# Second aggregation of a graph layer: sources gathered once per edge tile, and summed with the one-hot matrix as the stationary operand

## The chip, the cores and the metric

The kernel runs as one program on one core of a Trainium2 chip. The metric is the device time of one execution in microseconds (us), as the median of several. A profile of one execution stands beside the times. Its engines are PE (TensorE matmuls; PEld are its weight loads), DVE (VectorE), ACT (ScalarE), POOL (GpSimd) and SP (SyncE, which only issues DMAs and counts semaphores).

## The reference, cut to what matters

The whole reference has four layers (graph attention, routed feed-forward, mean aggregation, routed feed-forward), each after a layer norm and added to its input. The change touches the third layer, and the lists of edges that the first phase makes for it. There are 3125 nodes with 512 features, in 25 tiles of 128 nodes, and 50000 edges, sorted by their target `dst`.

```python
def _L1_gnn_ref(x, edge_index, W_l, W_r, b):
    src, dst = edge_index[0], edge_index[1]
    n = x.shape[0]
    msg = x[src]
    agg = segment_sum(msg, dst, num_segments=n)
    deg = segment_sum(ones((src.shape[0],)), dst, num_segments=n)
    mean = agg / maximum(deg, 1.0)[:, None]
    h = mean @ W_l + b + x @ W_r
    return h * sigmoid(h)

x = x + _L1_gnn_ref(_layernorm(x), edge_index, L1_gnn_W_l, L1_gnn_W_r, L1_gnn_b)
```

## The kernel before

**Work lists.** The edges are cut into 392 tiles (`NET`) of 128 edges. The targets are cut into 25 blocks of 128 nodes. Since the edges are sorted, an edge tile mostly lies in one target block; where a block ends inside a tile, the tile is worked on twice. So there are `NIT1` = 392 + 24 = 416 items, pairs of a tile and a block. `phase_first` makes for every item the 128 source rows (`K.src1`, a column of indices), the negated target within the block (`K.nrel1`) and the block (`K.blk1`). It fetches the edge words for the items with indirect DMAs, between work on the first layer.

**The aggregation, `phase_mean`.** Everything is written out item by item, without loops on the chip. For an item n:

- POOL gathers 128 rows of 512 floats (256 KB) of the normed table into a slot of the ring `G` (`MR` = 20 slots), with an indirect DMA (L1143). It waits until the item 20 places earlier has been summed.
- ACT makes the 128x128 one-hot matrix `oh` of edge against target with two activations, `far` (L1163) and `oh` (L1168), in rings of 4 and 8.
- PE multiplies (L1192). `G` is the stationary operand: four matmuls of 128x128, one for each quarter of the features, with `oh` moving, so the sum stands in PSUM with the features on the partitions. Each 32-bit matmul shows as two weight loads and two matmuls in the profile, so an item has 8 of each. PE first waits for the one-hot (`ready`), the gather (`got`) and a free PSUM bank of four (`MB` = 4, semaphore `added`).
- DVE adds the bank to the block's place in `acc` (L1232). The block comes from a register that it loads per item (L1226).

Between the items, at fixed places in every 16 (`own_tile`), PE also computes x @ W_r + b for the 25 node tiles: it transposes a tile loaded by SP (`turn`, L1200, after item 2 of the 16), ACT copies it (L1180), PE multiplies it by W_r (`product`, L1208, after item 12), and DVE adds the bias and writes `own` (L1236). SP loads the tiles ahead (L1152), and at the end the weights W_l of the next phase (L1153).

**The next phase, `phase_sage`.** For each of the 25 node tiles, `acc` has the features on the partitions and is used as the stationary operand as it is, with W_l moving (L1972, four matmuls of 512 columns, into a ring of four banks `psH`). DVE multiplies by the degree factor and adds `own` (L2004), ACT takes the sigmoid (L1937), DVE makes the new x and its norm statistics (L2019 to L2025), and some steps later a tile is normed (L2014), transposed by PE (L1979, `psN`), and multiplied by the router's weights (L1964). The order is written out by hand over `STEPS` steps.

## Time and profile before

| | us |
|---|---|
| median of 3 runs | 2657.59 |
| lowest and highest | 2653.9, 2662.48 |
| the profiled execution, its own time | 2635.4 |
| its span from first to last instruction | 2633.6 |
| of it `phase_mean`, 1131.6 to 1776.8 | 645.2 |
| of it `phase_sage`, 1776.8 to 1914.1 | 137.3 |

The rest of the span (the first layer, the first feed-forward before 1131.6 and the last one after 1914.1) is nearly untouched. PE is busy for 79% of the whole span, but that mixes stages with different limits. The stage of the aggregation is to be read by itself: which engine waits for which, how long a wait is, and how regularly it comes back.

### The profile page before, as it was taken

To read this page: it belongs to the slowest core of one execution; us is meant where nothing else is said; L and a number is where in the kernel's file an instruction comes from. 1 tells how busy PE (TensorE), PEld (TensorE's weight loads), DVE (VectorE), ACT (ScalarE), POOL (GpSimd) and SP (SyncE) were. 2 spreads that over 40 slices of the span, in tenths; PEclk is the share of its full clock that TensorE was granted. 3 is DMA by queue.
4 is the path that set the end of the run, shared out by engine and by line. 5 is a ranking of instruction groups with operands and counts; after the bars stand their busy time and mean duration, and the time that the engine had idled before them with its cause. 6 is when DMAs were issued, how large, how long until landed. Compare 5 with 4: busy or idle time off the path is not lost. (4 is left out here: it accounts for less than half of the span.)

```text
span 2633.6 us, 38663 instructions
## 1 busy us (share of the span) xinstructions
PE 2083.8 (79%) x11222; PEld 1536.3 (58%) x11222; DVE 1419.2 (54%) x3015; ACT 996.3 (38%) x3215; POOL 1053.6 (40%) x1073
## 2 busy tenths in 40 slices
PE   6937777777778635247888788889889999999998
PEld 4725555555556223146767677675644788888634
DVE  6626778777878852444444444457675222222343
ACT  2314666666667412434444444443400111111100
POOL 1155666666662404256666666640000211111231
PEclk9968999999999767669999999999899999999999
DMA  4666777777772734766666666749531899999752
GB/s 142 118 197 179 209 210 213 215 212 211 214 209 75 273 122 89 194 219 191 184 187 181 189 184 182 203 130 327 197 123 37 278 368 364 366 359 374 237 205 94
DMA packets 278042, 543.81 MB, mean 206 GB/s; under 512 B 44001, under 2 KB 122049, under 8 KB 277677
## 3 DMA queue, kind: packets, MB, share of 16 engines
q0 software_dynamic: 82592, 268.48, 36.1%
q1 hardware_dynamic: 177219, 240.65, 27.3%
q10 hardware_dynamic: 18058, 32.64, 3.7%
q8 instruction: 76, 1.25, 0.2%
q14 instruction: 97, 0.79, 0.1%
HBM read 455.87 MB, written 86.57 MB: 206 GB/s over the span
## 5 line engine op out<-in xcount | busy, mean ns | idle before, releaser
L1192 PE MATMUL g_psA<-g_oh,g_G 128*128 128x128 f32 x3328 | 424.1, 285 | 179.7 <-DVE acc L1232 91.5
L837 POOL DMA_INDIRECT g_G<-tab,src_of_item x440 | 447.0, 1016 | 253.8 <-issue 118.7
L1192 PEld LDWEIGHTS g_psA<-g_oh,g_G 128*128 128x128 f32 x3328 | 402.7, 199 | 211.2 <-issue 202.6
L903 PE MATMUL g_psA<-g_G,g_oh 128*128 128x261 f32 x1760 | 455.3, 404 | 73.7 <-issue 39.9
L1143 POOL DMA_INDIRECT g_G<-tab,src_of_tile x416 | 393.1, 945 | 278.3 <-PE g_psA L1192 105.3
L1232 DVE TENSOR_TENSOR acc<-acc,g_psA 128x512 f32 x416 | 285.7, 687 | 332.1 <-PE g_psA L1192 219.5
L960 ACT ACTIVATE g_G<-g_G 128x64 f32<-128x64 f32 x1760 | 425.5, 336 | 2.2 <-issue 2.1
L903 PEld LDWEIGHTS g_psA<-g_G,g_oh 128*128 128x128 f32 x1760 | 326.1, 195 | 149.3 <-issue 54.9
L1168 ACT ACTIVATE g_oh<-g_far,ones 128x128 f32<-128x128 f32 x416 | 164.0, 394 | 313.1 <-PE g_psA L1192 254.0
L2344 PE MATMUL mo_bank<-mo_xT,mo_w 128*128 128x128 f32 x2304 | 269.1, 275 | 0.3 <-issue 0.3
L2344 PEld LDWEIGHTS mo_bank<-mo_xT,mo_w 128*128 128x128 f32 x2304 | 263.0, 192 | 1.0 <-issue 1.0
L2247 POOL DMA_INDIRECT mo_g<-tab,mo_slot x72 | 68.1, 945 | 456.1 <-PE mo_bank L2334 326.8
L2271 PE MATMUL mo_bank<-own,s 128*128 128x512 f32 (+1 forms) x448 | 177.9, 556 | 5.7 <-issue 3.5
L1066 DVE TENSOR_TENSOR acc<-acc,g_psA 128x522 f32 x220 | 152.9, 695 | 51.0 <-PE g_psA L903 37.4
L2547 DVE TENSOR_TENSOR mo_sg<-mo_sg,mo_bank 128x256 f32<-128x256 f32 x72 | 30.3, 421 | 267.4 <-ACT mo_sg L2387 267.4
L1163 ACT ACTIVATE g_far<-iota,negrel_of_tile 128x128 f32<-128x128 f32 x416 | 160.8, 387 | 2.5 <-PEq L129 2.5
L1052 DVE TENSOR_TENSOR g_G<-g_G 128x512 f32<-128x512 f32 x220 | 150.6, 684 | 0.5 <-ACT g_G L951 0.5
L2271 PEld LDWEIGHTS mo_bank<-own,s 128*128 128x128 f32 x448 | 81.0, 193 | 97.8 <-issue 97.7
L2354 PE MATMUL mo_bank<-mo_w,mo_hT 128*128 128x512 f32 x288 | 135.4, 593 | 0.0
L2371 ACT ACTIVATE mo_ssg<-mo_bank 128x512 f32<-128x512 f32 (+1 forms) x28 | 15.4, 551 | 263.2 <-PE mo_bank L2271 230.9
L2387 ACT ACTIVATE mo_sg<-mo_bank 128x256 f32<-128x256 f32 x72 | 27.6, 383 | 215.4 <-PE mo_bank L2344 215.4
L2284 PE MATMUL mo_bank<-s,mo_shT 128*128 128x512 f32 x200 | 94.2, 630 | 12.7 <-issue 6.3
(416 smaller groups left out, 2498.1 us busy)
## 6 DMA issues: line engine op xcount, KB each, us to landing
mo_w<-in_L_ffn_w SPq DMA_DIRECT2D x216, 512.0 KB
ys<-mo_y ACTq DMA_DIRECT2D x72, 256.0 KB
g_ot<-reld SPq DMA_DIRECT2D x26, 512.0 KB
ys<-sg_zeros SPq DMA_DIRECT2D x24, 512.0 KB, 4.7
g_G<-tab,src_of_item POOLq DMA_INDIRECT x440
g_pen<-pend SPq DMA_DIRECT2D x208, 32.0 KB
g_G<-tab,src_of_tile POOLq DMA_INDIRECT x416
tab<-fi_row SPq DMA_DIRECT2D x25, 261.0 KB, 2.9
```

Of the source, the lines that this page charges most:

```text
L837: q.indirect_dma_start(G[:, j % RING, :], None, tab0, bass.IndirectOffsetOnAxis(K.src[:, j:j + 1], 0)).then_inc(gs[g % 3], 16)
L903: ins = tens.matmul(psA[u][:, f, 0:HW], oh[:, n % OR, h, :], G[:, r + h, f * HW:(f + 1) * HW], start=(h == 0), stop=(h == SUP - 1))
L960: ins = sc.activation(x, x, ACT.Copy, scale=G[:, r, hd * HC + HD:(hd + 1) * HC])
L1052: vv.tensor_tensor(x, x, w.unsqueeze(3).to_broadcast([P, SUP, HV, HD]), ALU.mult).then_inc(ready, 1)
L1066: vv.tensor_tensor(a1, a1, psA[u][:, :, 0:HW], ALU.add).then_inc(added, 1)
L1143: g.indirect_dma_start(G[:, n % MR, :], None, table, bass.IndirectOffsetOnAxis(K.src1[:, n:n + 1], 0)).then_inc(got[n % MR], 16)
L1163: sc.activation(far[:, n % MT, :], K.iota[:], ACT.Abs, bias=K.nrel1[:, n:n + 1]).then_inc(apart, 1)
L1168: sc.activation(oh[:, n % MO, :], far[:, n % MT, :], ACT.Relu, bias=K.ones[:, 0:1], scale=-1.0).then_inc(ready, 1)
L1192: ins = tens.matmul(psA[n % MB][:, cols], G[:, n % MR, cols], oh[:, n % MO, :], start=True, stop=True)
L1232: vv.tensor_tensor(a1, a1, psA[n % MB][:], ALU.add).then_inc(added, 1)
L2271: ins = nc.tensor.matmul(o[c % 2][:, 0:w_], s13[:, i, kt, f * P:(f + 1) * P], xnT[:, tiles[0]:tiles[-1] + 1, kt * P:(kt + 1) * P], start=( ...
L2344: ins = tens.matmul(eH[um][:, c * P:(c + 1) * P], w13[:, qm, kt, c * P:(c + 1) * P], xT[:, um, kt, :], start=(kt == 0), stop=(kt == KT - 1))
```

## The change

**In `phase_first`**, the source rows are now listed per tile (392) and not per item. They come with one plain DMA on ACT's queue in place of four indirect ones. A new list `K.til1` holds for each item its tile's number plus one; it is made with one more iota on POOL and two small operations on DVE. The big lists of the first layer are freed before the aggregation.

**In `phase_mean`**, POOL gathers each tile once: 392 gathers in place of 416. The ring has 32 slots. Gather j waits until item j - 8 is summed, because up to 24 items more than tiles can have passed. SP waits for each gather in turn and counts them in one semaphore `landed`, and its own loads of node tiles stand between these waits. PE loads the item's tile number into a register one item ahead (`home`) and waits for `landed` against it. It then does a single matmul (L1219 of the changed kernel): the one-hot is stationary and the 512 columns of `G` move, so the sum has the nodes on the partitions. The W_r and the bias lie in buffers that are later used for other weights. SP issues the loads of W_l after the last gather has landed.

**In `phase_sage`**, `acc` now has the nodes on the partitions, so each tile is transposed first (four PE transposes into `psT`, an ACT copy to `xT`), and its product follows one step later. `psH` has two banks and no longer four. All later steps stand one place further back, and `STEPS` grows from 32 to 33.

On PE in `phase_mean`, from one `turn` to the next (16 items; the rows count the matmuls as they are written, before they are split in two). Before:

```order
L1200 MATMUL g_psU<-ident,g_xr 128x128 x4
L1192 MATMUL g_psA<-g_oh,g_G 128x128 x40
L1208 MATMUL g_psP<-g_wr,g_xrT 128x512 x4
L1192 MATMUL g_psA<-g_oh,g_G 128x128 x24
L1200 MATMUL g_psU<-ident,g_xr 128x128 x4
```

After, two items and the product between them (`tile_of_item` is the list `K.til1`; ISA are register operations; `s` is the buffer in which W_r now lies):

```order
L1213 TENSOR_LOAD tile_of_item
L1213 ISA x2
L1219 ISA
L1219 MATMUL g_psA<-g_G,g_oh 128x512
L1235 MATMUL g_psP<-s 128x512 x4
L1213 TENSOR_LOAD tile_of_item
L1213 ISA x2
L1219 ISA
L1219 MATMUL g_psA<-g_G,g_oh 128x512
```

Four matmuls of 128 columns per item have become one of 512, behind one register load and three register operations.

On PE in `phase_sage`, at the step where the normed tiles begin. Before (`psN` is the transpose of the normed tile, `psG` the router's product):

```order
L1972 MATMUL sg_psH<-s,acc 128x512 x4
L1979 MATMUL sg_psN<-ident,sg_xn 128x128 x4
L1964 MATMUL sg_psG<-sg_gT,own 128x64 x4
L1972 MATMUL sg_psH<-s,acc 128x512 x4
L1979 MATMUL sg_psN<-ident,sg_xn 128x128 x4
```

After:

```order
L2012 MATMUL sg_psT<-ident,acc 128x128 x4
L2019 MATMUL sg_psH<-s,sg_xT 128x512 x4
L2026 MATMUL sg_psN<-ident,sg_xn 128x128 x4
L2012 MATMUL sg_psT<-ident,acc 128x128 x4
L2019 MATMUL sg_psH<-s,sg_xT 128x512 x4
L2026 MATMUL sg_psN<-ident,sg_xn 128x128 x4
L2003 MATMUL sg_psG<-sg_gT,own 128x64 x4
```

Four transposes stand ahead of every product, and that product is the one of the tile before.

The core of the diff:

```diff
-        K.src1 = sb("src_of_tile", [P, NIT1], I32)
+        K.src1 = sb("src_of_tile", [P, NET], I32)
+        K.til1 = sb("tile_of_item", [1, NIT1], I32)
...
             for q in range(LQ):
-                for j, t in enumerate((esrc, edst[1])):
-                    g.indirect_dma_start(di1[:, q, j, :], None, t.rearrange("s (h e) -> (s h) e", h=SUP),
-                                         bass.IndirectOffsetOnAxis(cnti1[:, q:q + 1], 0)).then_inc(got1, 16)
+                g.indirect_dma_start(di1[:, q, :], None, edst[1].rearrange("s (h e) -> (s h) e", h=SUP),
+                                     bass.IndirectOffsetOnAxis(cnti1[:, q:q + 1], 0)).then_inc(got1, 16)
...
+            c.dma_start(si1[:], esrc.rearrange("s (h e) -> (s h) e", h=SUP)
+                        .rearrange("(q p) e -> p q e", q=LQ)).then_inc(srcl, 16)
...
+                    ch(vv.tensor_tensor(tilf[:], irow[:], psY[0:1, 0:NIT1], ALU.subtract))
                     vv.tensor_copy(K.blk1[:], psY[0:1, 0:NIT1]).then_inc(blkread1, 1)
+                    vv.tensor_copy(K.til1[:], tilf[:])
...
-MR = 20
+MR = 32
...
-            for n in range(NIT1):
-                wait(g, summed, n - MR + 1)
-                g.indirect_dma_start(G[:, n % MR, :], None, table,
-                                     bass.IndirectOffsetOnAxis(K.src1[:, n:n + 1], 0)).then_inc(got[n % MR], 16)
+            for j in range(NET):
+                wait(g, summed, j - MR + NX + 1)
+                g.indirect_dma_start(G[:, (j + 1) % MR, :], None, table,
+                                     bass.IndirectOffsetOnAxis(K.src1[:, j:j + 1], 0)).then_inc(got[j % MR], 16)
...
-            for i in range(NT):
+            def own_load(i):
                 wait(s, turned, i - 1)
                 s.dma_start(xr[:, i % 2, :], table[i * P:(i + 1) * P, :]).then_inc(xl[i % 2], 16)
+            own_load(0)
+            own_load(1)
+            for j in range(NET):
+                s.wait_ge(got[j % MR], (j // MR) * 16 + 16)
+                s.sem_inc(landed, 1)
+                i, r = divmod(j - 10, OWN_AT)
+                if r == 0 and 0 <= i < NT - 2:
+                    own_load(i + 2)
...
-            def item(n):
+            def home(n):
+                return t.value_load(K.til1[0:1, n:n + 1], min_val=1, max_val=NET)
+            def item(n, tile1):
                 t.wait_ge(ready, n + 1)
-                t.wait_ge(got[n % MR], (n // MR) * 16 + 16)
+                t.wait_ge(landed, tile1)
                 wait(t, added, n - MB + 1)
-                for kt in range(KT):
-                    cols = slice(kt * P, (kt + 1) * P)
-                    ins = tens.matmul(psA[n % MB][:, cols], G[:, n % MR, cols], oh[:, n % MO, :], start=True, stop=True)
-                ins.then_inc(summed, 1)
+                tens.matmul(psA[n % MB][:], oh[:, n % MO, :], G[:, ds(tile1 % MR, 1), :].rearrange("p o d -> p (o d)"),
+                            start=True, stop=True).then_inc(summed, 1)
...
+            at = home(0)
             for n in range(NIT1):
-                item(n)
+                ahead = home(n + 1) if n + 1 < NIT1 else None
+                item(n, at)
+                at = ahead
...
             for n in range(STEPS):
+                u = n % 2
                 if n < NT:
-                    wait(t, hs, n - SH + 1)
+                    wait(t, cop, n - 1)
                     for kt in range(KT):
-                        ins = tens.matmul(psH[n % SH][:], acc[:, n, kt * P:(kt + 1) * P], w[:, kt, :],
+                        ins = tens.transpose(psT[u][:, kt * P:(kt + 1) * P], acc[:, n, kt * P:(kt + 1) * P], K.ident[:])
+                    ins.then_inc(turned, 1)
+                m = n - 1
+                if 0 <= m < NT:
+                    t.wait_ge(cop, m + 1)
+                    wait(t, hs, m - 1)
+                    for kt in range(KT):
+                        ins = tens.matmul(psH[m % 2][:], xT[:, m % 2, kt, :], w[:, kt, :],
                                           start=(kt == 0), stop=(kt == KT - 1))
                     ins.then_inc(prod, 1)
```

## Rows read from the trace of the kernel before

**Rows 1.** Busy time per engine, clock, DMA share, GB/s: aggregation; next phase

```profile
core 0: us, PE busy (x) PEld busy (x) DVE busy (x) ACT busy (x) POOL busy (x), PEclk, DMA share, GB/s
1131.60:1776.80 645.20, 519.11 (x3629) 448.71 (x3629) 309.66 (x442) 279.05 (x857) 393.14 (x417) 0.95 0.64 184
...
1776.80:1886.30 109.50, 109.50 (x412) 60.58 (x412) 84.15 (x206) 41.80 (x72) 0.92 (x1) 1.00 0.84 293
1886.30:1914.10 27.80, 18.48 (x92) 17.94 (x92) 12.25 (x51) 12.42 (x23) 0.00 (x0) 0.57 0.23 86
```

**Rows 2.** Waits in the aggregation: us in total, times, longest

```profile
ACT g_oh L1168 <- PE g_psA L1192: 254.0, 171, 3.6
DVE acc L1232 <- PE g_psA L1192: 219.5, 130, 3.0
...
PE g_psA L1192 <- DVE acc L1232: 91.5, 69, 3.2
```

**Rows 3.** Timeline from 1429 us: start, length, instructions, idle before

```profile
1430.43 4.14 PE L1192 MATMUL g_psA<-g_oh,g_G 128*128 128x128 f32 x32 [1.60 <-DVE acc L1232]
...
1435.51 0.69 DVE L1232 TENSOR_TENSOR acc<-acc,g_psA 128x512 f32 x1 [2.22 <-PE g_psA L1192]
...
1436.35 0.96 PE L1192 MATMUL g_psA<-g_oh,g_G 128*128 128x128 f32 x3 [1.78 <-DVE acc L1232]
```

**Rows 4.** Timeline from 1439 us, around a product

```profile
1439.84 3.60 PE L1208 MATMUL g_psP<-g_wr,g_xrT 128*128 128x512 f32 x8
1440.27 0.19 PEld L1208 LDWEIGHTS g_psP<-g_wr,g_xrT 128*128 128x128 f32 x1 [0.24 <-issue]
...
1443.27 3.96 PE L1192 MATMUL g_psA<-g_oh,g_G 128*128 128x128 f32 x34
...
1444.54 0.69 DVE L1232 TENSOR_TENSOR acc<-acc,g_psA 128x512 f32 x1 [1.53 <-PE g_psA L1192]
```

**Rows 5.** Timeline at the stage's start, POOL and PE

```profile
1132.36 1.02 POOL L1143 DMA_INDIRECT g_G<-tab,src_of_tile  x1 [44.72 <-POOLq L129]
...
1136.22 0.95 POOL L1143 DMA_INDIRECT g_G<-tab,src_of_tile  x1 [0.30 <-issue]
1137.47 0.95 POOL L1143 DMA_INDIRECT g_G<-tab,src_of_tile  x1 [0.30 <-issue]
...
1140.46 1.41 PE L1192 MATMUL g_psA<-g_oh,g_G 128*128 128x128 f32 x5 [64.01 <-DMA g_G<-tab,src_of_tile]
```

**Rows 6.** DMA issues: KB each, median us to landing

```profile
s<-in_L_ffn_sw SPq DMA_DIRECT2D x3, 1024.0 KB, 7.6
...
e_g<-tab,ew_ix POOLq DMA_INDIRECT x16, 4.1
```

**Rows 7.** Register loads of PE (first layer): count, ns min/median/max

```profile
L850 PEldq TENSOR_LOAD <-blk_of_item x220: 293/298/700, 151.9 to 833.5; - x110
L850 PEldq FUSED_REGOPS  x220: 151/151/707, 152.5 to 833.9; - x110
```

**Rows 8.** Timeline of the next phase: first product, and a transpose between products

```profile
1777.16 27.73 PE L1972 MATMUL sg_psH<-s,acc 128*128 128x512 f32 x64
...
1780.90 0.75 DVE L2004 SCALAR_TENSOR_TENSOR sg_h<-sg_psH,rdeg,own 128x512 f32<-128x512 f32 x1 [4.01 <-PE sg_psH L1972]
...
1804.73 0.60 PE L1979 MATMUL sg_psN<-ident,sg_xn 128*128 128x128 f32 x4
...
1805.17 3.60 PE L1972 MATMUL sg_psH<-s,acc 128*128 128x512 f32 x8
...
1805.37 0.60 ACT L1940 ACTIVATE own<-sg_psN 128x512 f32<-128x512 f32 x1 [1.89 <-PE sg_psN L1979]
```

**Rows 9.** Timeline of the first layer, PE and DVE from 700 us

```profile
703.51 0.25 PE L853 MATMUL g_psD<-a,g_ot 128*128 x4
703.61 2.01 PE L903 MATMUL g_psA<-g_G,g_oh 128*128 128x261 f32 x8
...
705.24 0.56 DVE L988 TENSOR_REDUCE g_z<-g_psD 128x128 f32<-128x384 f32 x1 [3.90 <-PE g_psD L853]
```

More of the change, by code:

```diff
@@ L1866, in phase_sage @@
         eps = p.sb("eps", [P, 1])
[L1867 removed]
+        psT = [p.ps(f"psT{u}", [P, D]) for u in range(2)]
+        psH = [p.ps(f"psH{u}", [P, D]) for u in range(2)]
         psN = [p.ps(f"psN{u}", [P, D]) for u in range(2)]
```

79 lines of the change are left out of this document (49 added, 30 removed).

## The prediction

> **What bounds the kernel now.** I read the busy times by stage first, then the totals of the waits inside the stage of the aggregation, and then a few microseconds of its timeline.
>
> The stage lasts 645.2 us, and no engine fills it: PE is busy for 519, POOL for 393, DVE for 310, ACT for 279 us, and the DMA engines for 0.64 of it [rows 1]. The reader is to see that the largest waits go round in a ring. ACT waits for PE for 254 us, DVE waits for PE for 219.5 us, and PE waits for DVE for 91.5 us [rows 2].
>
> The timeline shows the ring. PE starts an item at 1430.43 us, and the merged row holds 32 matmuls, which are four items. The addition of the first of them starts only at 1435.51 us, after DVE has idled for 2.22 us. It takes 0.69 us, and PE starts its next item at 1436.35 us [rows 3]. So the first item's sum was seen 5.08 us after its start, though its 8 matmuls need some 0.9 us (34 in 3.96 us, with the last one's length, [rows 4], so 0.11 us each). There are four banks, so four items go round in 5.92 us, 1.48 us each. That times 416 is 616 us; with 8.1 us of start (1132.36 to 1140.46 [rows 5]) and some longer stalls it makes the stage's 645. The bound is this latency, divided by four banks, not PE's work.
>
> The latency isn't always there. After a product, an item that starts at 1443.27 us is added at 1444.54 us, 1.27 us later [rows 4]. What delays the other sums, no row says. I come back to it, since it decides the result.
>
> **The aggregation, gathers.** POOL's issues stand 1.25 us apart when nothing holds them (1136.22 to 1137.47, with 0.95 us busy and 0.30 us between [rows 5]). 391 such steps after the first issue, 1132.36 + 391 x 1.25 = 1621.1 us, is when the last of 392 gathers can be issued. Per item this is 392/416 x 1.25 = 1.18 us. This is below the 1.48 us of the ring, and is the next bound if the ring gets faster. The DMA engines moved 184 GB/s in this stage and 293 in the next at a share of 0.84 [rows 1]; at the new pace it would be about 184 x 645/500 = 237, so I don't take them as a bound.
>
> **The aggregation, PE.** An item is now one 32-bit matmul of 512 columns. The product shows its price: 8 matmuls from 1439.84 us, and the next instruction's start at 1443.27, so 3.43/8 = 0.43 us each, and an item has two: 0.86 us, against 0.9 us now. The weight load of 0.19 us lies beside the running matmul [rows 4]. For 16 items it is 13.8 us, plus the product's 3.4 and four transposes at 0.44 us (1804.73 to 1805.17 [rows 8]), 17.7 us. POOL needs 16 x 1.18 = 18.9 us for the same. So PE fits under POOL by 6%. The register load costs 0.30 + 0.15 us on PE's sequencer [rows 7], with waits and register operations about 0.8 us. It runs ahead by one item beside the array, and so is put at nothing; without that cover it would be up to 0.8 us per item.
>
> The Trainium skill speaks against that cover: the page "TensorE: Matmul & The Clock Gate", Part 3, says that a weight load overlaps a running matmul only in another row group, and its section on LDWEIGHTS gives 128/1.2 = 107 ns for 128 columns. By that rule an item would take 2 x (0.43 + 0.11) = 1.08 us and 16 items with the rest about 22 us, more than POOL's 18.9. In the product's rows the matmuls stand 0.43 us apart with their loads inside, so the trace doesn't agree; it becomes a rival below.
>
> **The aggregation, the ring of banks.** One-hot, ring and addition are unchanged. With a time L from an item's start to its addition, four banks let an item pass every (L + 0.84)/4 us, 0.84 being an addition with what follows it (1435.51 to 1436.35 [rows 3]). It falls below POOL's 1.18 us when L is under 3.9 us. The two ends for L are 1.27 us [rows 4] and 5.08 us [rows 3]. I take the low end. First, where matmuls are 512 columns wide, the sum is seen at once: the first product of the next phase starts at 1777.16 us, takes 3.43 us of starts, and DVE reads it at 1780.90 us [rows 8]. Second, the same shape in this very stage came just before the prompt case. Third, PE handles 4 instructions per item in place of 16. Against it speaks the first layer, where matmuls of 261 columns follow small ones: the small ones start at 703.51 us and take 0.25 us, and DVE, idle for 3.90 us, sees them at 705.24 us [rows 9]. So lateness isn't bound to the short matmuls alone, though 1.5 us of it would do no harm here.
>
> **The end and the start.** The ring is longer, but gather j waits for item j - 8. At the start this leaves 8 tiles in flight or in stock, about 10 us at 1.25. A gather takes about 4.1 us to land (the nearest kind with a time [rows 6]), and the product holds PE for 3.4 us, so it is just enough; I allow 6 us for stalls (0 to 15). The SP relay is one wait and one count per gather, small beside 1.25 us. Its loads of node tiles wait for a `turn` that is done before those gathers are issued. At the end W_l's megabyte is now issued after the last landing: 1621.1 + 4.1 + 0.4 + 7.6 [rows 6] = 1633.2, whereas the last item needs 0.86 + 0.69 us after that landing and is covered. With 1 us for the barrier and 6 for stalls the stage ends at 1640 and not at 1776.8: **137 us less**.
>
> **The next phase.** PE is busy for all of 109.5 us up to 1886.3 [rows 1], so what it gets more is paid in full: 25 x 0.44 = 11 us. The copy of 0.60 us on ACT [rows 8] lies beside the 3.4 us of the previous product, except for the first tile (about 1 us with its transposes). The normed tiles come one step later, some 2 us at the end, where PE runs at the lower clock (0.57 [rows 1]). Two banks `psH` for four leave DVE 3.4 us plus the transposes to fetch a product; DVE is busy 84 of 109.5 us, so between 0 and 6 us are lost at the group ends. Together **+14 us** (11 to 20).
>
> **The first phase.** Four indirect DMAs less, one plain one, some operations of 0.2 us: -1 to +1 us, I take 0.
>
> **The sum.** The profiled execution took 2635.4 us, 1.8 more than its span; the median of the runs is 22 us above it. -137 + 14 = -123 us, so 2512 for a profiled execution and 2657.6 - 123 = **2535 us** for the median. With stalls of 0 to 15 us, -1 to +1 in the first phase and 11 to 20 in the next it is 2525 to 2552.
>
> **Rivals.**
> A, the forecast: L falls below 3.9 us and POOL's gathers set the pace. 2525 to 2552 us.
> B, the sums still come late, but less so, or the register path on PE isn't hidden. L = 4.5 gives (4.5 + 0.84)/4 = 1.34 us per item, 0.16 more than 1.18 over 416 items: +66 us, 2601. The range of this case is 2552 to 2640. For it speaks the first layer [rows 9], where PE loads registers too.
> C, the other side: the lateness doesn't depend on the matmuls' shape. The ring stays at 1.48 us per item, the gathers saved give nothing since POOL isn't the bound, the next phase costs 14 us more and the late load of W_l up to 7. That is 2658 + 14 to 21 = 2672 to 2679. It decides from the L at which the stage loses less than 14 us: (L + 0.84)/4 x 416 = 602, so L above 4.95 us. For it: that nothing in the rows explains the lateness. Against: rows 4 and 8.
> D, the one-hot's weight load isn't hidden. An item is 2 x (0.43 + 0.19) = 1.24 us by the row's 0.19, 16 of them with the product and the transposes are 23.7 us, 1.48 per item, and the total about 2535 + 0.3 x 416 = 2660, no change. By the skill's 107 ns it would be 1.37 per item, +79, about 2614 (an estimate from its page). Rows 4 speak against it.
> That the change doesn't do what it says I exclude: the order on PE has one matmul per item.
>
> **Chances.** A 0.56, B 0.22, C 0.15, D 0.07 (of which 0.03 between B and no change). A measurement tells about 0.3%, 8 us. Faster: A, B and a little of D, 0.79; the same 0.05; slower 0.16. The range holds A and B and ends at 2640; its low end is 2522, for stalls of nothing and a gate tail that costs nothing.
>
> **What would show it.** The stage of the aggregation about 508 us, POOL's issues 1.25 us apart nearly throughout with few waits for PE, and DVE's additions about 1.3 us after the item's start. PE's matmuls of this line 0.43 us apart within an item. W_l issued some 12 us before the stage ends. The next phase about 151 us, PE full to its router tail. If instead additions come in groups of three or four after 4 to 5 us, B or C holds. If PE is full in the stage and POOL waits for it, D or the register path. The prediction is wrong in its main term if L doesn't fall below 3.9 us.

## The result and the profile after

The changed kernel takes 2651.15 us (median of 20 runs), the kernel before, on the same chips, 2660.03 us (20 runs). The ratio is 0.9964, with a 95% interval of 0.9951 to 0.9978: 9 us faster. The forecast was 2535 us with a range that ended at 2640. So the sign was right, and the main term, the aggregation, was wrong by some 125 us.

The busy times by stage, as in [rows 1]. First the aggregation, then the next phase in its two parts:

```profile
core 0: us, PE busy (x) PEld busy (x) DVE busy (x) ACT busy (x) POOL busy (x), PEclk, DMA share, GB/s
...
1146.20:1779.40 633.20, 526.12 (x1132) 210.40 (x1132) 309.38 (x442) 291.85 (x857) 370.65 (x392) 0.91 0.61 178
...
1779.90:1886.30 106.40, 106.27 (x444) 61.84 (x445) 72.86 (x175) 46.91 (x83) 0.96 (x1) 0.98 0.81 282
...
1900.00:1928.10 28.10, 21.24 (x105) 20.40 (x103) 12.99 (x52) 13.14 (x24) 0.00 (x0) 0.57 0.22 85
```

The aggregation lasts 633.2 us in place of the 645.2 of [rows 1]; about 508 was forecast. The next phase lasts 148.2 us, its end still at clock 0.57. PE has a third of its matmuls and is still busy for 526 us.

The profiled execution of after, span 2651.5 us, is longer than that of before, 2633.6. 12 of the 18 us lie in the first layer's aggregation, whose code is the same: 718 us there, 730 here. This goes by the chip and not by the kernel. The eight kernels of this study that were profiled on chips 0 and 10 have 715 to 722 us in that stage, the ten on chips 7, 13 and 15 have 726 to 735; and the kernel before takes 2635 to 2637 us on the first two chips, 2655 to 2660 on the others. By its 2635.4 us, before's profile is of the first kind, after's is of the second. So totals are compared by the timed ratios alone, and a difference of some 10 us between the stages of two profiles can be the chip's.

The waits of the stage, against [rows 2]:

```profile
ACT g_oh L1194 <- PE g_psA L1219: 205.3, 195, 5.2
DVE acc L1262 <- issue: 148.9, 97, 4.3
...
POOL g_G L1159 <- PE g_psA L1219: 109.6, 102, 5.0
DVE acc L1262 <- PE g_psA L1219: 96.5, 61, 4.4
```

DVE waits 245 us, as before 219.5, but now 148.9 of it is "issue": time in which the profile shows no other engine that it waited for. POOL waits for sums for 110 us. The ring of waits is still there. New are the lengths of register instructions. PE's come first, then DVE's, and last the same instructions of DVE in the kernel before (count, ns min/median/max):

```profile
L1213 PEldq TENSOR_LOAD <-tile_of_item x416: 3/300/1411, 1153.0 to 1775.3; - x139
L1213 PEldq SEQ_ASSERT  x416: 3/18/725, 1153.6 to 1775.8; - x139
L1256 DVEq TENSOR_LOAD <-blk_of_tile x416: 3/302/1396, 1153.0 to 1777.9; - x139
L1256 DVEq SEQ_ASSERT  x416: 3/23/1410, 1153.6 to 1778.4; - x139
...
L1226 DVEq TENSOR_LOAD <-blk_of_tile x416: 296/302/325, 1138.5 to 1774.6; - x139
L1226 DVEq FUSED_REGOPS  x416: 190/190/190, 1138.8 to 1775.0; - x139
L1226 DVEq SEQ_ASSERT  x416: 23/23/33, 1139.1 to 1775.2; - x139
```

A check that takes 18 ns in most items takes 725 in some. I call a sequencer instruction stretched (the expectations have a shorter word for it) when it takes 0.64 to 0.78 us, where the values pile up; by that count 168 of PE's 2127 and 177 of DVE's 2081 in the stage are stretched, spread over loads, checks, register operations and waits alike. The kernel before has none in the same instructions of DVE, and its sums are late too, by 4.3 us on the mean where after has 3.5. So the stretched instructions can't be all that makes sums late. Where they are late in the kernel before, ACT and POOL see it at the same moment as DVE, whose row in [rows 3] is at 1435.51 us:

```profile
1435.40 0.40 ACT L1168 ACTIVATE g_oh<-g_far,ones 128x128 f32<-128x128 f32 x1 [2.22 <-PE g_psA L1192]
...
1435.57 0.94 POOL L1143 DMA_INDIRECT g_G<-tab,src_of_tile  x1 [1.23 <-PE g_psA L1192]
```

The trace's record of PE's semaphore has three posts at 1435.31, 1435.41 and 1435.50 us, for items that started at 1430.43, 1431.39 and 1432.29. It is PE's side of the handover that is late there, and not one receiver. Whether the matmuls end late or only their posts, the trace can't tell, since it models the ends of matmuls.

In the changed kernel, POOL's rows come first, then PE's and DVE's, from three timelines:

```profile
1335.80 0.95 POOL L1159 DMA_INDIRECT g_G<-tab,src_of_tile  x1 [0.30 <-issue]
1337.06 0.95 POOL L1159 DMA_INDIRECT g_G<-tab,src_of_tile  x1 [0.30 <-issue]
1339.15 0.94 POOL L1159 DMA_INDIRECT g_G<-tab,src_of_tile  x1 [1.14 <-PE g_psA L1219]
...
1334.55 1.88 PE L1219 MATMUL g_psA<-g_G,g_oh 128*128 x4
1336.88 1.12 PE L1219 MATMUL g_psA<-g_G,g_oh 128*128 x2 [0.45 <-issue]
1340.60 5.83 PE L1219 MATMUL g_psA<-g_G,g_oh 128*128 x9 [2.60 <-DVE acc L1262]
...
1339.62 0.69 DVE L1262 TENSOR_TENSOR acc<-acc,g_psA 128x512 f32 x1 [3.97 <-PE g_psA L1219]
1341.24 0.69 DVE L1262 TENSOR_TENSOR acc<-acc,g_psA 128x512 f32 x1 [0.93 <-remote]
```

Additions go in the items' order: that of 1339.62 us is of an item that started at 1333.20, and the item of 1334.55 is added at 1341.24, 6.7 us later, where [rows 3] has 5.08. POOL has issued at 1.25 us until then, and is now held by the same sums. Where the gathers have ended (the last issue is at 1747.7 us), the picture is another one:

```profile
1761.72 16.47 PE L1219 MATMUL g_psA<-g_G,g_oh 128*128 x38
...
1772.86 3.17 DVE L1262 TENSOR_TENSOR acc<-acc,g_psA 128x512 f32 x4 [0.15 <-DVE acc L1262]
1776.18 3.18 DVE L1262 TENSOR_TENSOR acc<-acc,g_psA 128x512 f32 x4 [0.15 <-DVE acc L1262]
```

19 items in 16.47 us, 0.87 us each, with additions behind each other. These are the same instructions on the same engines; the gathers are missing. That made theory 1: gathers in flight slow the sequencers of PE and DVE and the posting of sums, and this in turn holds POOL.

### The profile page after: what moved, and what is told of

Its sections match the earlier page's. It is cut to its first block and busy times, and to the rows that moved or that the text cites. A ratio compares the mean times of both kernels' runs of the same rounds, so it can differ in the third digit from the quotient of the medians.

```text
span 2651.5 us, 35975 instructions
## 1 busy us (share of the span) xinstructions
PE 2120.1 (80%) x8826; PEld 1325.6 (50%) x8826; DVE 1421.5 (54%) x3018; ACT 1022.5 (39%) x3240; POOL 1022.9 (39%) x1046
## 5 line engine op out<-in xcount | busy, mean ns | idle before, releaser
L1219 PE MATMUL g_psA<-g_G,g_oh 128*128 x832 | 434.0, 664 | 161.2 <-issue 136.4
L917 PE MATMUL g_psA<-g_G,g_oh 128*128 128x261 f32 x1760 | 475.5, 418 | 66.8 <-DVE g_G L1066 41.1
L1159 POOL DMA_INDIRECT g_G<-tab,src_of_tile x392 | 370.6, 946 | 276.4 <-PE g_psA L1219 109.6
L1262 DVE TENSOR_TENSOR acc<-acc,g_psA 128x512 f32 x416 | 285.7, 687 | 321.0 <-issue 148.9
L917 PEld LDWEIGHTS g_psA<-g_G,g_oh 128*128 128x128 f32 x1760 | 339.8, 203 | 145.0 <-DVE g_G L1066 55.2
L1219 PEld LDWEIGHTS g_psA<-g_G,g_oh 128*128 128x128 f32 x832 | 159.4, 209 | 412.3 <-issue 410.8
```

Of the source, the lines that this page charges most:

```text
L917: ins = tens.matmul(psA[u][:, f, 0:HW], oh[:, n % OR, h, :], G[:, r + h, f * HW:(f + 1) * HW], start=(h == 0), stop=(h == SUP - 1))
L1159: g.indirect_dma_start(G[:, (j + 1) % MR, :], None, table, bass.IndirectOffsetOnAxis(K.src1[:, j:j + 1], 0)).then_inc(got[j % MR], 16)
L1219: tens.matmul(psA[n % MB][:], oh[:, n % MO, :], G[:, ds(tile1 % MR, 1), :].rearrange("p o d -> p (o d)"), start=True, stop=True).then_inc( ...
L1262: vv.tensor_tensor(a1, a1, psA[n % MB][:], ALU.add).then_inc(added, 1)
```

## The experiments

Eighteen kernels ran. Each line of this table is from one profile, besides the ratio. † marks profiles of the quicker kind of chip (the kernel before by its time). "Per gather" is the time from the first to the last issue by the number of steps. "Stretched" goes by the length alone, so it can count a wait that just lasted that long: the 91 of a_pace3 and the 20 of b_side are all semaphore waits of PE. L is the mean over 416 items of the time from the item's first matmul to its addition, paired in order. The ratio is of the total to the kernel before, on the same chip. Where a kernel sums other rows (marked *), later phases can route tokens otherwise: most of these load 228 expert weights of 512 KB in place of 216 and spend 732 to 739 us in the last phase in place of 709 to 718. For them I go by the stage.

| kernel | stage us | per gather us | L us | stretched PE / DVE | ratio (95%) |
|---|---|---|---|---|---|
| before† | 644.6 | 1.51 | 4.3 | 0 / 0 | 1 |
| after | 633.2 | 1.54 | 3.5 | 168 / 177 | 0.9964 (0.9951-0.9978) |
| a_nogather* | 479.0 | none after 32 | 1.5 | 8 / 9 | 0.937 (0.933-0.941) |
| a_plain* | 466.8 | plain, SP | 1.4 | 0 / 0 | 0.942 (0.938-0.947) |
| b_plain*† | 480.3 | plain, SP | 1.4 | 0 / 0 | 0.946 (0.944-0.948) |
| a_poolplain*† | 467.5 | plain, POOL, 1.11 | 1.4 | 0 / 0 | 0.947 (0.944-0.949) |
| a_plain_busy*† | 466.7 | plain, SP | 1.4 | 0 / 0 | 0.947 (0.944-0.950) |
| a_half* | 642.0 | 1.56 | 3.4 | 170 / 193 | 1.011 (1.007-1.016) |
| a_d64*† | 647.5 | 1.57 | 3.4 | 157 / 175 | 1.015 (1.013-1.018) |
| a_inorder* | 631.6 | 1.53 | 3.3 | 157 / 184 | 1.006 (1.004-1.007) |
| a_cap3 | 654.5 | 1.59 | 3.5 | 170 / 200 | 1.004 (1.002-1.006) |
| a_static*† | 595.3 | 1.44 | 3.4 | 0 / 0 | 0.986 (0.983-0.988) |
| a_multi† | 642.2 | 1.54 | 2.9 | 72 / 66 | 1.004 (1.002-1.005) |
| b_swap | 657.6 | 1.53 | 3.6 | 0 / 173 | 1.006 (1.004-1.008) |
| a_bank6 | 633.7 | 1.54 | 5.6 | 177 / 210 | 0.996 (0.994-0.998) |
| b_side* | 633.8 (its sums: 539) | 1.61 | 2.7 | 20 / 0 | 1.005 (1.004-1.007) |
| a_pace1† | 630.1 | 1.53 | 3.2 | 176 / 209 | 1.001 (1.000-1.003) |
| a_pace2 | 640.0 | 1.55 | 3.9 | 228 / 273 | 0.997 (0.995-0.999) |
| b_pace2 | 660.2 | 1.54 | 4.6 | 0 / 0 | 1.002 (1.001-1.004) |
| a_pace3† | 655.3 | 1.66 | 1.4 | 91 / 0 | 1.013 (1.009-1.017) |

### Are the gathers the cause?

The gathers end after 32 tiles:

```diff
             for j in range(NET):
+                if j >= MR:
+                    break
                 wait(g, summed, j - MR + NX + 1)
...
-                s.wait_ge(got[j % MR], (j // MR) * 16 + 16)
+                s.wait_ge(got[j % MR], 16)
```

> The changed kernel with gathers for the first 32 tiles only; the later items read the tiles that lie in the ring, so the sums leave out the other 360 tiles' rows. All other instructions of PE, DVE, ACT and the waits are the same. Theory 1 (gathers in flight slow the sequencers): after the first 40 us no slow sequencer instructions, PE is the bound: 416 items at 0.86 us and 25 products with transposes at 3.87 us make 455 us, with the start 470 to 490, the stage in place of 633; total 2490 to 2510. Theory 2 (PE's own instructions): the slow ones stay at 150 or more and the stage ends above 580 us; total above 2600.

Measured: 479.0 us, 8 stretched ones on PE, L 1.5 us. These are theory 1's numbers; theory 2 falls. Then the same 256 KB per tile by plain DMAs, from SP:

```diff
-                g.indirect_dma_start(G[:, (j + 1) % MR, :], None, table,
-                                     bass.IndirectOffsetOnAxis(K.src1[:, j:j + 1], 0)).then_inc(got[j % MR], 16)
+                s.dma_start(G[:, (j + 1) % MR, :], table[(j % (NT - 1)) * P:(j % (NT - 1) + 1) * P, :]).then_inc(
+                    got[j % MR], 16)
```

> The changed kernel with each gather replaced by a plain DMA of the same 256 KB (a contiguous tile of the table) that SP issues; POOL only relays the landings. The sums are of other rows than the reference's. Theory 1a (bytes in flight are the cause, whoever issues them): slow sequencer instructions stay above 100 on PE, stage 580 us or more. Theory 1b (it needs POOL's generated descriptors): no slow ones after the start, and the stage is bounded by PE's 455 us plus start, 470 to 500 us, or by the landing of a tile each 1.2 us if the queue is slower than that; total 2490 to 2520. Theory 2 (PE's own instructions): above 150 slow ones, stage about 633.

> The kernel before, with each gather of the aggregation replaced by a plain DMA of the same 256 KB that SP issues (the sums are of other rows than the reference's). Theory 1 (POOL's gathers in progress make sums late, in the kernel before too): the item's sum is seen about 1.3 us after its start, PE is full, 416 items at 0.9 us and 25 products with transposes at 3.9 us make 470 us, the stage 480 to 510 us in place of 645; total 2490 to 2530. Theory 2 (the kernel before is late by its short matmuls, and only the changed one by gathers): stage above 600, total above 2610.

Measured: 466.8 and 480.3 us, nothing stretched. The stage of both kernels in one row each, a_plain first:

```profile
1140.20:1607.10 466.90, 456.27 (x1132) 206.22 (x1132) 309.48 (x442) 293.98 (x857) 0.00 (x0) 0.99 0.74 241
...
1132.30:1612.50 480.20, 470.32 (x3628) 422.34 (x3628) 309.30 (x442) 294.34 (x857) 0.00 (x0) 0.99 0.72 248
```

PE is full in both. More bytes per us move (241 and 248 GB/s) than with gathers (178 and 184), and nobody is slowed. So it isn't DMA traffic as such. And it is the kernel before too: its ring of banks, which [rows 2, 3] show, was an effect of the gathers.

### Bytes, descriptors, rows, or POOL?

```diff
 a_half:      G[:, (j + 1) % MR, 0:D // 2] <- table.rearrange("n (h d) -> (n h) d", h=2)
 a_d64:       G[0:P // 2, (j + 1) % MR, :], K.src1[0:P // 2, j:j + 1]
 a_inorder:   indices 128 t + p, from an iota, in place of K.src1
 a_poolplain: g.dma_start(G[:, (j + 1) % MR, :], table[...]) on POOL
 a_plain_busy: as a_plain, and POOL does five memsets of 48 columns per tile
```

> The changed kernel, but each gather fetches half a row: 128 descriptors of 1 KB in place of 2 KB, and the other half of the ring stays zero, so half of the sums is left out. POOL's work and the number of descriptors are the same, the bytes are half. Theory 1a (the bytes of gathers in flight are what slows the sequencers): slow ones fall to under a half (below 85 on PE), and the stage comes down to POOL's 1.25 us per gather, 500 to 540 us; total 2520 to 2560. Theory 1b (the descriptors or POOL's writing of them, not the bytes): slow ones stay above 130 on PE and the stage stays above 600 us; total 2620 to 2655. Theory 2 (PE's own instructions) also says 633, unchanged.

> The changed kernel, each gather fetching rows for 64 partitions only: 64 descriptors of 2 KB in place of 128, the other half of the ring is zero, so half of the sources is left out. Bytes are the half as with the half rows, but the descriptors too. Theory 5 (the number of descriptors decides): slow ones fall to 90 or fewer on PE, stage 490 to 560 us, total 2510 to 2580. Theory 6 (each gather instruction costs the same, however many descriptors): slow ones stay near 170, stage 620 to 645 us, total 2640 to 2690.

> The changed kernel with indirect gathers whose indices are 0 to 127 plus a multiple of 128, so 128 rows that lie one behind the other, as the plain DMAs took (other rows than the reference's are summed). Theory 16 (the scattered addresses make the difference between POOL's indirect and plain DMAs): no slow sequencer instructions and a stage of 467 to 520 us, total 2500 to 2555. Theory 8 (the indirect instruction itself does, whatever rows it names): slow ones above 130 on PE, stage 620 to 645, total 2635 to 2665.

> The changed kernel, each gather replaced by a plain DMA of 256 KB that POOL itself issues (other rows than the reference's are summed). It is to be read beside the same with SP as the issuer (stage 467 us, no slow sequencer instruction). Theory 7 (any DMA that POOL issues, whose descriptors it writes itself, slows the others' sequencers): slow ones above 100 on PE, stage above 600 us, total above 2620. Theory 8 (only the indirect ones do): no slow ones, stage 467 to 520 us, total 2500 to 2555.

> The changed kernel with plain DMAs from SP in the gathers' place, as before, and POOL busy with five small memsets per tile in place of issuing. Theory 11 (it is POOL's being busy, whatever it does, that delays the others): slow ones above 80 on PE and the stage above 540 us, total above 2580. Theory 7 or 8 (it is POOL's DMA instructions): no slow ones on PE or DVE, stage 467 to 480 us unless the memsets take over 1.1 us per tile, total 2500 to 2515.

Half the bytes took 642.0 us, half the descriptors too 647.5 us, and rows that lie one behind the other 631.6 us. All three keep 157 to 170 stretched ones on PE. So theories 1a, 5 and 16 fall. POOL's own plain DMAs took 467.5 us, POOL busy with something else 466.7 us, and neither has a stretched one. So theories 7 and 11 fall and theory 8 stands: it is the indirect form of POOL's DMA, whatever it carries. That a_poolplain's DMAs went the same way otherwise shows in the stage's DMA queues: after and a_poolplain both put 31360 packets with 102.79 MB through q0, "software_dynamic". The same two lines of PE and DVE as above, in a_poolplain:

```profile
L1213 PEldq TENSOR_LOAD <-tile_of_item x416: 294/300/323, 1141.9 to 1597.6; - x139
L1213 PEldq SEQ_ASSERT  x416: 18/18/18, 1142.6 to 1598.1; - x139
...
L1256 DVEq TENSOR_LOAD <-blk_of_tile x416: 296/302/334, 1141.9 to 1600.2; - x139
L1256 DVEq SEQ_ASSERT  x416: 23/23/33, 1142.5 to 1600.8; - x139
```

The check is 18 ns in all 416 items, where it went up to 725. The section "🔬 SWDGE vs HWDGE vs iDMA" of the Trainium skill's page "DMA: Bandwidth & Descriptors" says that all DMAs issued from GpSimd have descriptors written by it in software, and warns of one interference, with DVE's fast modes. Here plain ones of POOL do no harm (467.5 us), indirect ones do, and they delay PE as well as DVE (168 and 177 stretched ones in after), so the page's rule doesn't cover it.

### Is there a safe number or rate of gathers?

a_cap3 lets at most three be in flight; the pace kernels put small memsets behind each gather:

```diff
+                if j >= 3:
+                    g.wait_ge(got[(j - 3) % MR], ((j - 3) // MR) * 16 + 16)     # a_cap3
...
+                for f in range(3):                                               # a_pace3; 1, 2 in the others
+                    wait(g, filled, 3 * j + f)
+                    g.memset(filler[:], 0.0).then_inc(filled, 1)
```

> The changed kernel, with one wait more on POOL: gather j is issued only when gather j-3 has landed, so at most three are in flight. The result is complete. Theory 1 (gathers in flight slow the register loads, asserts and register operations of the sequencers of PE and DVE from 0.02-0.3 us to 0.70 us each, which makes the sums late and holds POOL): the slow ones, 168 on PE's and 177 on DVE's sequencer in the aggregation stage of the changed kernel, fall to less than a third; a gather takes about 4.1 us to land, 4.1/3 = 1.37 us apart, so 392 of them take 537 us and the stage 545 to 580 us in place of 633; total 2565 to 2600. Theory 2 (the lateness is PE's own, from its instructions and register loads, whatever the gathers do): the slow ones stay at about 170, and the stage stays at 633 or gets longer by the new wait; total 2650 to 2680.

> The changed kernel, complete, with one small memset (48 columns) on POOL behind each gather, so that gathers stand about 1.4 to 1.5 us apart at the closest instead of 1.25. Theory 9 (the slow state sets in when gathers follow each other at 1.25 us and stays away below some rate): slow ones under 60 on PE, the stage is 392 x 1.45 = 570 plus start and end, 585 to 600 us in place of 633, total 2600 to 2620. Theory 10 (each gather brings its share of delay, whatever the spacing): slow ones 150 or more, stage 633 to 660, total 2650 to 2680.

> The changed kernel, complete, with three small memsets on POOL behind each gather, about 1.7 to 1.8 us apart at the closest. Theory 9: almost no slow ones (under 20 on PE), additions about 1.3 us after the item's start, stage 392 x 1.75 = 686 plus start, 690 to 710 us, total 2705 to 2730. Theory 10: slow ones 120 or more, and the stage longer still, above 700.

> The changed kernel, complete, with two small memsets on POOL behind each gather. With one, gathers could still follow each other at 1.26 us (sums late, stage 630 us); with three they stood 1.64 us apart at the closest, and the sums came 1.4 us after the item's start (stage 655 us, all of it POOL's pace). Two put them about 1.45 us apart. Theory 9b (the lateness sets in only when gathers follow each other faster than some 1.45 us): mean time from item to addition below 1.8 us, stage 392 x 1.45 = 568 plus 16, 580 to 600 us, total 0.975 to 0.985 of before. Theory 9c (the chip carries a gather each 1.5 us on the mean, and any closer row of them brings lateness): mean above 2.5 us, stage 610 to 630, total 0.99 to 1.0 of before.

> The kernel before, complete, with two small memsets on POOL behind each gather of the aggregation. Theory 9b: sums prompt, below 2 us from item to addition in place of 4.3, stage 416 x 1.45 = 603 plus 16, 615 to 630 us in place of 645, total 0.988 to 0.995 of before. Theory 9c: sums late, stage 640 to 655, total 1.0 of before.

The cap doesn't make a sum prompter (L 3.5, 170 stretched ones) and costs 21 us of the stage, so theory 1's range falls. It doesn't settle whether the number in flight matters: at 1.25 us and the 4.1 us to land that the expectation takes, hardly more than three are in flight without it. One memset fits into the gap that POOL has anyway (the closest gathers stay 1.26 us apart), so a_pace1 (630.1 us, 176 stretched ones) tests little, and theory 9's 585 to 600 us is missed. Two put them at 1.45 us, and the sums are as late as ever, in both kernels; theory 9b falls. Three put them at 1.64 us, and the sums are prompt. (The stage is 655 us and not theory 9's 690 to 710, since the memsets took less than assumed.) POOL's timeline in a_pace3, and DVE's waits from 1150 to 1750 us:

```profile
1601.23 0.95 POOL L1161 DMA_INDIRECT g_G<-tab,src_of_tile  x1
1602.18 0.54 POOL L1165 MEMSET g_filler<- 128x48 f32 x3
1602.88 0.95 POOL L1161 DMA_INDIRECT g_G<-tab,src_of_tile  x1
...
DVE acc L1267 <- PE g_psA L1224: 302.8, 280, 3.6
```

DVE now waits for PE 280 times and never for "issue", since PE waits for tiles: L is 1.41 us, 3 of 416 items come later than 2.5 us, and the stage is POOL's 391 x 1.656 = 647 us and 8 more. But that is longer than what it replaces. At every closer spacing, 1.25 or 1.45, the mean ends between 1.51 and 1.59 us per gather. Theory 9c fits, though both stages are longer than it said (640.0 for 610 to 630, 660.2 for 640 to 655): beside this work the kernel gets an indirect gather each 1.5 us or so; issued faster, they come with late sums, which hold POOL until the mean fits. A gather lands 3.3 us after its issue in a_pace3, so two are in flight there and not three: whether the spacing or the number in flight decides, no run separates.

> The kernel before with plain DMAs from SP in the gathers' place (stage 480 us with POOL idle), and POOL issuing 392 real gathers of 256 KB into a buffer of its own that nobody reads, four in flight at most, waiting for nothing else (the sums are of other rows than the reference's; ring of 18 in place of 20 tiles). It cuts the circle: PE and DVE wait for no gather, POOL waits for no sum. Theory 7 (indirect DMAs that POOL issues slow the others): while they run, sums are seen 3 to 5 us late, the stage is 560 us or more, total above 2565. Theory 12 (gathers slow nobody, only waiting for them does): stage 480 to 495, total 2490 to 2510. It shows too whether POOL holds 1.25 us per gather when it is free: then its 392 end about 490 us after the first; if the chip takes a gather each 1.5 us only, after about 590 us.

```diff
+            for n in range(NET):
+                if n >= 4:
+                    g.wait_ge(sgot[n % 4], (n // 4) * 16)
+                g.indirect_dma_start(side[:, n % 4, :], None, table,
+                                     bass.IndirectOffsetOnAxis(K.src1[:, n:n + 1], 0)).then_inc(sgot[n % 4], 16)
```

Here nobody waits for the gathers, and they wait for no sum. L is still 2.7 us against 1.4 in b_plain, and PE's last item starts at 1682 us, 538 after the stage's start, against 480 for the whole stage. Theory 12 falls, and theory 7's 3 to 5 us and 560 us aren't reached: without the circle the sums are about half as late. The test is not clean, since plain and indirect DMAs together fill the DMA engines (share 1.03), which by itself may delay what it measures.

```profile
core 0: us, PE busy (x) PEld busy (x) DVE busy (x) ACT busy (x) POOL busy (x), PEclk, DMA share, GB/s
1160.00:1560.00 400.00, 374.36 (x2756) 326.01 (x2755) 226.77 (x335) 211.82 (x652) 224.61 (x238) 1.00 1.03 379
1690.00:1770.00 80.00, 0.00 (x0) 0.00 (x0) 0.00 (x0) 0.00 (x0) 60.20 (x64) 0.50 0.72 208
```

The second row is the finding: with PE, DVE and ACT idle, 64 gathers go in 80 us, 1.25 us each. Between 1160 and 1560 us, beside them, 238 in 400 us, 1.68 each, where they also wait for landings. The 1.5 us is no limit of POOL's alone.

One more thing sets the gathers apart, and it limits how far the waits can be read. While they run, records of semaphore posts are missing from the trace. Of the 416 posts of the items' sums it has 409 in before, 289 in after and 331 in b_side; of DVE's 416 posts behind them 303, 236 and 179. In b_plain, a_plain and a_poolplain it has all 416 of both, in a_pace3 406 and 403, and in before and after none is missing from a few us behind the last gather on. So some of DVE's "issue" in after can be waits for PE whose record is lost, and of a stretched instruction it is open how much is its own time and how much that of its record. The stage's length and the timed ratios aren't read from these records.

### Instructions, banks, and the parts of the change

```diff
 a_static: home(n) -> 1 + n * NET // NIT1;  blk -> n * NT // NIT1       (no register loads)
 a_multi:  one register load for eight items, on PE and on DVE
 a_bank6:  MB = 6, one psU and one psP
 b_swap:   before, with tens.matmul(psA[n % MB][:], oh[:, n % MO, :], G[:, n % MR, :]) and after's next phase
```

> The changed kernel with constants in place of the tile's and the block's number, so no register loads on PE and DVE in the aggregation; gathers as before, sums wrong. PE's sequencer has about 1 instruction beside the matmuls per item in place of 5, DVE's about 1 in place of 5. Theory 3 (while gathers run, every sequencer instruction has a chance of about one in eleven to take 0.7 us, so the loss goes with the number of instructions): under 60 slow ones on PE and 60 on DVE, stage 500 to 560 us, total 2520 to 2580. Theory 4 (the stall comes with the gathers, at a rate in time, whatever instructions an engine has): the sums stay late by 3 to 4 us as in the kernel before, which has no register loads on PE, and the stage stays at 600 to 645, total 2620 to 2665.

> The changed kernel, complete, with the tile's and block's numbers loaded for eight items by one register load with one check, on PE and on DVE: 2 sequencer instructions per item fewer on each, 3 in place of 5. Theory 3 (a chance per instruction): slow ones 168 to about 100 on PE and 177 to about 105 on DVE, stage about 633 - 0.7 x 70 = 580 to 600 us, total 2600 to 2620. Theory 4 (a rate in time): stage 620 to 640, total 2640 to 2660.

> The changed kernel, complete, with six banks for the sums of items in place of four (one in place of two for the transposes and for the products). Theory 15 (late sums hold PE only by the ring of banks, a longer ring hides them): (4.7 + 0.84)/6 = 0.92 us per item, POOL's 1.25 us per gather bounds, stage 505 to 560 us, total 2525 to 2580. Theory 13 (about 1.5 us per gather, held by POOL's wait for the sums and the slowed sequencers): stage 620 to 640, total 2640 to 2660.

> The kernel before with the one-hot held still (one matmul of 512 columns per item) and the next phase of the changed kernel, which this needs; complete. It keeps one gather per item (416) and has no register load on PE. Theory 13 (the time of the stage is some 1.48 us per gather, whatever PE does, and PE's register loads cost the changed kernel what its 24 gathers fewer give): stage 620 to 645 us, next phase +12, total about the same as both kernels, 0.995 to 1.005 of before. Theory 14 (the matmul's shape is what brings sums late, with few sequencer instructions it is prompt): stage 530 to 560, total 2550 to 2580.

a_static: 595.3 us, 1.44 per gather, none stretched (hardly any are left), and sums as late as before (L 3.4). Its time lies between theories 3 and 4, 5 us short of 4's range. The lateness doesn't need register loads, but with them the stage is 38 us longer (35 against a_pace1, 47 against a_multi, which ran on the same kind of chip). a_multi took away less than its expectation says, only the loads (1763 sequencer instructions on PE for 2127; checks and register operations stay one per item). More than half of the stretched ones went, and nothing was gained: so they are a symptom, and it isn't their number that is paid. Why constants gain and one load for eight items doesn't stays open. a_bank6 shows that banks are not the bound: six let the sums come later (L 5.6) and the gathers at 1.54 us as ever. b_swap is the change without "once per tile": stage 657.6 us, total +16 us against before; its 416 gathers stand 1.53 us apart. Both are above theory 13's ranges (620 to 645 us, 0.995 to 1.005) and far from theory 14's. It also shows what the stretching hangs on: with the wide matmul DVE has 173 stretched ones, with the short ones, in before and b_pace2, none, under the same gathers.

b_swap (1.0061) and after (0.9964) ran beside kernels before of 2657 and 2660 us, so turning the matmul costs 16 us, 9.5 of them in the next phase by this profile (12 in after's), and what else the change does, with gathering once, is worth about 26 us (17 to 35 by the ends of the two intervals). a_pace1 and a_multi, both near the changed kernel, have 1.001 and 1.004 on the quicker chips, where the changed kernel itself wasn't timed: whether it gains there is open.

No version beat both kernels beyond its uncertainty: a_bank6 (0.9961) and a_pace2 (0.9972) are the changed kernel's 0.9964 again.

## Why the prediction was wrong, point by point

**The step that failed** is the bound: the ring of banks first, and behind it POOL's issues 1.25 us apart. "It falls below POOL's 1.18 us when L is under 3.9 us" was to decide. L did fall below it, to 3.5 us on the mean, so by the formula an item passes each (3.5 + 0.84)/4 = 1.08 us and POOL sets the pace, 508 us. The stage took 633.2 us, at 1.536 us per gather. The formula doesn't give the kernel before either: with its mean L of 4.3 us it says 1.29 us per item, where the items start 1.53 us apart. The 5.08 us was one of its later sums, and that it led to 1.48 us was luck. So the sign that was to show the main term wrong, an L above 3.9 us, stayed away, and the term was wrong all the same. What the runs show in its place is a price of about 1.5 us per indirect gather beside this work, in both kernels, which is gone with plain DMAs of the same bytes (466.8 and 480.3 us).

**The step before it** failed too: "I take the low end. First, where matmuls are 512 columns wide, the sum is seen at once". L was to fall from 5.08 to 1.27 us by the shape, and the prompt places in [rows 4] and [rows 8] were prompt for another reason. In [rows 8], the next phase, there are no gathers at all. In [rows 4] a product of 3.43 us had just passed, which probably gave what was late time to come. Plain DMAs show that the shape doesn't make sums prompt: b_plain, with the short matmuls, has 1.4 us, as a_plain has with wide ones. Beside gathers the wide form alone brings 3.6 us (b_swap) for 4.3.

**Evidence that was there.** The prediction itself says "What delays the other sums, no row says", and then forecast as if the shape did. Two things could have shown it. The maximum of 700 ns in [rows 7], in a line whose median is 298, I read as a price of 0.30 us. And the end of the stage before: the last gather is issued at 1758.06 us, and PE then runs the last 19 items without a stop, with additions behind each other. I didn't look for what differs there. Rows of before from 1765 us on, PE and DVE:

```profile
1764.84 10.44 PE L1192 MATMUL g_psA<-g_oh,g_G 128*128 128x128 f32 x92
...
1769.54 3.18 DVE L1232 TENSOR_TENSOR acc<-acc,g_psA 128x512 f32 x4 [0.15 <-DVE acc L1232]
```

**Gathers.** "Issues stand 1.25 us apart when nothing holds them" is right (0.94 to 0.95 us and 0.30 between, in both kernels), and that this is the next bound is wrong: the mean stays at about 1.5 us, and was there before the change as well (1.51). That the DMA engines' share would allow 1.18 per item is right and beside the point. The account of the stage by the two profiles: before, 415 steps of 1.508 us = 625.7, plus 0.7 ahead and 18.1 after the last issue, 644.6. After, 391 steps of 1.536 = 600.7, plus 0.7 and 31.7, is 633.2 with rounding. 24 gathers fewer at 1.51 us would be 36 us; 11 of them go to the slightly slower step (391 x 0.028), and 13.6 to the tail. That step can be the chip's, since before's profile is of the quicker kind.

**The tail** was missed. "The last item needs 0.86 + 0.69 us after that landing and is covered" holds only if PE keeps up. The ring lets gather 391 go when 384 of 416 items are summed, so up to 32 items are left behind it. In the profile 30 items start after it: 25.8 us at 0.86, with one product and its transposes (3.9) and the last sum and addition (about 2) this is the 31.7 us. It was 18.1 with a ring of 20. W_l was issued at 1752.0 us and the stage ended 27.4 us later, under that tail, so the forecast that this load would come last was wrong, at no cost.

**PE.** Right: 38 matmuls in 16.47 us is 0.43 us each, the weight load inside; rival D falls. By Part 3 of the Trainium skill's page "TensorE: Matmul & The Clock Gate", a weight load overlaps a running matmul only in another row group, and the prediction had 1.08 us per item from it; the trace doesn't agree, with 0.87 us. 16 items with product and transposes at 17.7 us make 460 for 416; a_plain's stage took 466.8 with PE busy for 456. The register loads, put at nothing, are hidden there, also right; beside gathers they are not, 35 to 47 us by a_static.

**Banks.** a_bank6 changes the divisor of "(L + 0.84)/4" to 6, and L goes up to 5.6: (5.6 + 0.84)/6 = 1.07 us, where the items start 1.50 us apart. The ring held PE only in part: in before 159 of 412 items start within 0.3 us of the end of the addition that frees their bank, in after 22. L is what adapts.

**The next phase.** +14 us forecast (11 to 20), +12.0 measured (136.1 to 148.1). The transposes stand where they should:

```profile
1790.49 0.60 PE L2012 MATMUL sg_psT<-ident,acc 128*128 128x128 f32 x4
1790.93 3.60 PE L2019 MATMUL sg_psH<-s,sg_xT 128*128 128x512 f32 x8
```

0.44 us each, 25 of them 11 us, as worked out. **The first phase** took 1.9 us more, against -1 to +1; over the twenty profiles it varies from 144 to 152 us.

**The rivals.** C had half of the mechanism (the lateness doesn't depend on the shape; chance 0.15), kept the ring as the bound, and missed the size by 21 to 28 us, since it held that "the gathers saved give nothing". In a stage that goes by a price per gather each one that is gone would count, and b_swap, without the saving, is the slower one. But the two profiles don't add up to the 9 us: 11.4 less in the stage, 12.0 and 1.9 more in the next and the first phase. The chips differ, and there is no profile of before on the kind that was timed, so where the 9 us lie is not shown. B's range (2552 to 2640) ended 11 us short. The range was too narrow at the top. Case C was left out of it with too little chance, on two prompt places against a stage of mostly late sums. That the result lies between B and C was foreseen by neither.

## What to carry to other kernels

Before you cost a gain by "this wait disappears", find a place in the same trace where the wait is absent and list everything else that is absent there too; the right difference here was the gathers, not the matmul's shape. And test a formula for a bound on the whole stage's mean, not on the one spot that gave it. A circle of waits in which several engines wait for each other without one being full can be set by something none of them owns: replace one suspected source by a cheap stand-in of the same bytes (a plain DMA for a gather) before redesigning the others. Where a stage goes by a price per indirect gather, take away gathers; matmuls, banks and issue gaps gave nothing here, and a long prefetch ring adds its depth times PE's item to the tail.

## What the runs showed of the hardware

- Beside indirect DMAs that POOL issues at 1.25 or 1.45 us, sums are seen 2.7 to 5.6 us after the item's start on the mean, in place of 1.4. At 1.64 us they are prompt.
- With the wide matmul, single register loads, checks and waits of DVE, and of PE where it has them, then take 0.70 us in place of 0.02 to 0.30. With the short ones (before, b_pace2) DVE's take their usual time, and the sums are late all the same.
- While such gathers run, the trace misses a part of the semaphore posts (236 of DVE's 416 are there in after, 416 in a_plain).
- The lateness doesn't depend on bytes (256 or 128 KB), on descriptors (128 or 64 rows), or on whether the rows are scattered. Plain DMAs of POOL, with the same bytes and a mean of 1.11 us between issues, don't do it.
- A gather takes about 1.5 us on the mean (1.51 to 1.59 in the twelve kernels whose items wait for gathers, with register loads and a spacing below 1.64; 1.44 without the loads), but 1.25 us with the other engines idle.
- The first layer's aggregation, which gathers too, takes 715 to 722 us on two of the chips and 726 to 735 on the other three. With plain DMAs the stage of this study doesn't differ: 466.8 us on chip 7, 466.7 and 467.5 on chip 10.
- What indirect gathers and the late posts share (the index's way to POOL, or a path that the sequencers' posts take too) no run here tells. Not tried: indices from another place, a spacing and a number in flight changed apart from each other, and other engines busy without register work and without sums.
